# Sign weights packed two to a word, a second norm in two steps, and a rearranged last block

**Profiler page.** The page is one execution under the profiler, slowest core; times in us unless marked ns, Lnnn a source line. Parts: engine busy times, 40 slices in busy tenths (PEclk is TensorE's granted clock), DMA queues, the critical chain, the costliest instruction groups (busy, mean ns, idle before and its releaser), DMA issues.

```text
span 1914.6 us, 38141 instructions; the slowest of 8 cores (1900.8 to 1914.6 us)
## 1 busy us (share of the span) xinstructions
PE 1679.5 (88%) x15872; PEld 812.9 (42%) x15872; DVE 890.9 (47%) x1635; ACT 1324.1 (69%) x1402; POOL 121.1 (6%) x171
## 2 busy tenths in 40 slices
PE   4547789889988998989989999999999999996797
PEld 2334444444444444444444444444444444443343
DVE  7798846643564337333373331733234422124533
ACT  4667854367547865778768987789899899996120
POOL 1010001100110001000010000200001100001000
PEclk8568889999999998999999999999999999998898
DMA  9877662413341335213362142432143411233002
GB/s 266 220 223 231 181 81 57 129 51 87 80 128 45 104 67 133 74 47 105 68 163 59 57 111 68 128 90 65 57 119 96 124 48 52 65 74 80 22 3 42
DMA packets 117465, 186.70 MB, mean 98 GB/s; under 512 B 12592, under 2 KB 92464, under 8 KB 117296
## 3 DMA queue, kind: packets, MB, share of 16 engines
q1 hardware_dynamic: 103472, 133.93, 25.0%
q10 hardware_dynamic: 9216, 33.56, 6.0%
q0 software_dynamic: 4608, 16.78, 5.7%
HBM read 134.81 MB, written 49.42 MB: 96 GB/s over the span
## 4 chain that ended last, share of the span: by engine, by line
PE 64%; ACT 12%; DVE 12%; issue 8%; DMA 2%; POOL 0%; ACTq 0%; SPq 0%; DVEq 0%; POOLq 0%
PE ps_f L636 18%; PE ps_av L583 15%; PE ps_f L622 15%; PE ps_s L558 14%; ACT PT L681 5%; ACT g L696 4%; DVE stat L743 2%; ACT L681 1%; ACT L696 1%; DVE w1r L880 1%; DVE hst L849 1%; DMA w1raw<-w_in 1%; DVE y_win L771 1%; DVE w2r L897 1%; DVE xr L814 1%
## 5 line engine op out<-in xcount | busy, mean ns | idle before, releaser
L681 ACT ACTIVATE PT<-ps_s 128x1024 bf16<-128x1024 f32 (+3 forms) x1152 | 1034.2, 950 | 392.0 <-PE ps_s L558 360.6
L622 PE MATMUL ps_f<-xn2f,w1r 128*128 128x512 bf16 x2048 | 495.1, 386 | 5.8 <-DVE hst L849 2.7
L636 PE MATMUL ps_f<-w2r,g 128*128 128x512 fp8e4 x2048 | 491.1, 381 | 0.0
L583 PE MATMUL ps_av<-vt,PT 128*128 128x65 bf16 x8288 | 376.3, 196 | 77.4 <-DVE y_win L771 44.5
L849 DVE TENSOR_SCALAR hst<-ps_f,stat 128x512 f32<-128x512 f32 x256 | 207.0, 809 | 437.9 <-PE ps_f L622 372.9
L583 PEld LDWEIGHTS ps_av<-vt,PT 128*128 128x128 bf16 x8288 | 296.6, 98 | 255.4 <-issue 214.4
L558 PE MATMUL ps_s<-kq,kt 64*128 64x512 bf16 x1792 | 313.1, 392 | 27.0 <-ACT PT L681 24.0
L622 PEld LDWEIGHTS ps_f<-xn2f,w1r 128*128 128x128 fp8e4 x2048 | 186.1, 99 | 202.1 <-issue 14.0
L636 PEld LDWEIGHTS ps_f<-w2r,g 128*128 128x128 bf16 x2048 | 183.4, 98 | 178.8 <-issue 3.3
L558 PEld LDWEIGHTS ps_s<-kq,kt 64*128 64x128 bf16 x1792 | 75.3, 93 | 258.0 <-issue 135.4
L860 DVE TENSOR_TENSOR o<-ps_f,al2b 128x512 f32<-128x512 f32 x64 | 44.2, 691 | 294.2 <-PE ps_f L636 294.1
(11 more groups left out here) (54 smaller groups left out, 837.8 us busy)
## 6 DMA issues: line engine op xcount, KB each, us to landing
vt<-scr_v SPq DMA_DIRECT2D x280, 130.0 KB, 2.1
xr<-x_in SPq DMA_DIRECT2D x64, 512.0 KB, 5.5
kt<-scr_k SPq DMA_DIRECT2D x224, 128.0 KB, 2.6
w1raw<-w_in ACTq DMA_DIRECT2D x32, 512.0 KB, 6.1
out<-xr SPq DMA_DIRECT2D x32, 512.0 KB, 2.9
w2raw<-w_in ACTq DMA_DIRECT2D x32, 512.0 KB, 6.1
out<-o POOLq DMA_DIRECT2D x32, 512.0 KB, 5.6
scr_v<-xn SPq DMA_DIRECT2D x7, 1040.0 KB, 8.2
```

Source lines behind the costliest of these rows:

```text
L583: mm = pe.matmul(ps_av[:, h, 66 * qb:66 * qb + 65], PT[s % 3][:, h, P * qb:P * (qb + 1)], values[:, 65 * h:65 * h + 65], start=(kc == 0 an ...
L622: mm = pe.matmul(ps_f[b], w1r[:, hc, c, :], xn2f[w % 2][:, c, :], start=(c == 0), stop=(c == 7))
L636: mm = pe.matmul(ps_f[b], g[:, k, P * t:P * (t + 1)], w2r[:, k, 512 * dh:512 * (dh + 1)], start=(k == 0), stop=(k == 31))
L681: exp = act.activation(PT[s % 3][:, :, c0:512], ps_s[s % 2][:, :, c0:512], AF.Exp, bias=-SHIFT, scale=0.125).then_inc(s_exp, 1)
```

**Old kernel.**

| | before |
|---|---|
| time, median of 3 runs | 1913.72 us (1911.5 to 1913.94) |
| the profiled execution's own time, and its span | 1916.14 us, 1914.6 us |
| busy: TensorE / VectorE / ScalarE | 88% / 47% / 69% |
| mean granted TensorE clock, that core | 0.942 |
| bytes moved by the DMA queues | 186.70 MB |

**Task.**

```python
x = x + ln(attention(ln(x)))      # q = k = v, 16 heads of 64, causal, softmax
x = x + ln(ffn(ln(x)))
# ffn: h = gelu(x @ (alpha1 * sign(w1)).T + b1); out = h @ (alpha2 * sign(w2)).T + b2
# alpha = mean(|w|) of each row; w1 is 4096 x 1024, w2 is 1024 x 4096
# ln(v) = (v - mean) / sqrt(var + 1e-5)
```

**Patch.**

- Weights: the signs (1 byte each) of two neighbouring columns are seen as one 16-bit word. A weight tile takes 4 transposes instead of 8 and a copy of 512 words instead of a cast of 1024 elements. The matmuls then read the signs with a step of two bytes, and rows of w1, b1 and the columns of the normed block are permuted to match. All sums of absolute values go to VectorE.
- The norm step's `x1` is split: the residual in one event, the statistics of it in another (`x1s`); the planner lets tiles start earlier and lets VectorE's queue run further ahead.
- Last block: half of y's statistics are taken while attention still runs (`yhalf`); scaling and the copy after the transpose go to ScalarE; the residual stays in SBUF and is added on VectorE, followed by a plain store, where before it was stored and the result added to it by an accumulating DMA. Half of the last statistics are taken after the first half of each result.
- The planner's fallback (a piece when no step can run) stops 26 pieces short of the end of the seventh block's FFN until attention has ended.

```diff
+KEPT = 26
...
-                if at > pe + 0.1 or dve > pe + 0.5 or (w >= 2 and spot(sc_at)):
+                if at > pe + 0.1 or dve > pe + 1.3 or (w >= 2 and spot(sc_at)):
...
                 order.append(("x1", w, n % 4))
-                ready[t] = power(vector(ready[t], 3.1) + 0.1)
+                ready[t] = vector(ready[t], 1.45) + 0.1
                 stage_of[t] = 2
                 return True
...
+                order.append(("x1s", w, n % 4))
+                ready[t] = power(vector(ready[t], 1.75) + 0.1)
...
             if (turned >= i - 3 and LOAD_AT + LOAD * (i + 1) <= pe and act <= pe + GATE
-                    and (i % 2 or dve <= pe + 1.2)):
+                    and dve <= pe + 1.3):
...
+            if w == NW - 1 and 3 <= p < 7:
+                order.append(("yhalf", p - 3))
...
-        if try_piece():
+        if (av_at == NS or piece < 128 * (NW - 1) - KEPT) and try_piece():
...
-    w1r = sb("w1r", [P, 32, 8, P], SIGN)
-    w2r = sb("w2r", [P, 32, D], SIGN)
+    w1r = sb("w1r", [P, 32, 4, P, 2], SIGN)
+    w2r = sb("w2r", [P, 16, D, 2], SIGN)
+    w1w = w1r.rearrange("p h c r e -> p h (c r e)").bitcast(BF16)
+    w2w = w2r.rearrange("p k d e -> p k (d e)").bitcast(BF16)
...
-                        mm = pe.matmul(ps_f[b], w1r[:, hc, c, :],
+                        mm = pe.matmul(ps_f[b], w1r[:, hc, c // 2, :, c % 2],
...
-                                       w2r[:, k, 512 * dh:512 * (dh + 1)],
+                                       w2r[:, k // 2, 512 * dh:512 * (dh + 1), k % 2],
...
-                    for a in range(8):
+                    for a in range(4):
                         tr = pe.transpose(ps_fb[b][:, P * a:P * (a + 1)],
-                                          sw[hc % 4][:, P * a:P * (a + 1)], ident)
+                                          sww[hc % 4][:, P * a:P * (a + 1)], ident)
...
+                elif name == "xn2" and ev[1] == NW - 1:
...
+                    act.activation(xn[:, :, t, 1:P + 1].rearrange("p (c e) q -> p c e q", e=2),
+                                   xr[i % NX].rearrange("p (c q e) -> p c e q", q=P, e=2),
+                                   AF.Identity, scale=rs2[t], bias=nm2[t]
+                                   )._wait_ge(s_nm2, t + 1).then_inc(s_xn2, 1)
...
-                    if hc % 2:
-                        act.activation(sw[hc % 4], w1raw[hc % 4], AF.Abs,
-                                       accum_out=alpha1[:, hc:hc + 1]).then_inc(s_w1a, 1)
-                        act.wait_ge(s_w1a, hc // 2 + 1)
-                    act.activation(sw[hc % 4], w1raw[hc % 4], AF.Sign).then_inc(s_w1s, 1)
+                    act.activation(sw[hc % 4], w1raw[hc % 4], AF.Sign, saturate=False).then_inc(s_w1s, 1)
...
+                    if w == NW - 1:
+                        k = mark(last)
+                        last = dve.tensor_add(o2[t], o2[t], xr[TILE[("st", n)] % NX])._wait_ge(s_dv, k)
+                    last.then_inc(s_fin, 1)
...
-                    dve.tensor_copy(w1r[:, hc, :, :].rearrange("p c q -> p (c q)"), ps_fb[b], saturate=False
+                    dve.tensor_copy(w1w[:, hc, :], ps_fb[b][:, 0:512]
...
-                elif name == "w1a" and ev[1] % 2 == 0:
+                elif name == "w1a":
...
+                elif name == "fin" and ev[1] == NW - 1:
...
+                    sp.dma_start(out=out_t[n], in_=o2[t]).then_inc(s_last[t], 16)
```

More of the change, by code:

```diff
@@ L114, in try_tiles @@
     def try_tiles():
-        nonlocal pe, xn_free
-        open_ = [i for i, t in enumerate(tiles) if stage_of[t] < 4][:4]
-        for i in open_:
+        nonlocal pe, act, xn_free
+        open_ = [i for i, t in enumerate(tiles) if stage_of[t] < 5][:4]
+        for early, i in [(True, i) for i in open_ if tiles[i][0] == "st"] + [(False, i) for i in open_]:
             t = tiles[i]
@@ L124, in try_tiles @@
                 if tiles[i - 4] not in steps_done:
+                    if early:
+                        continue
                     break
                 loaded[t] = steps_done[tiles[i - 4]] + (12.0 if pe < 150 else 6.0)
+            if early and st > 1:
+                continue
             if kind == "ln1":
@@ L135, in try_tiles @@
                 at = loaded[t] if kind == "ln1" else normed[w] + 0.1
-                if at > pe + 0.1 or dve > pe + 0.5 or (w >= 2 and spot(sc_at)):
+                if at > pe + 0.1 or dve > pe + 1.3 or (w >= 2 and spot(sc_at)):
                     continue
                 order.append(("ln1s", n) if kind == "ln1" else ("ystat", w, n % 4))
-                ready[t] = power(vector(at, 1.75) + 0.1)
-                stage_of[t] = 1
-                return True
-            if st == 1 and kind == "st":
-                if loaded[t] > pe or dve > pe + 0.5 or (w >= 2 and spot(sc_at)):
+                ready[t] = power(vector(at, 1.1 if t[1] >= KCN - 4 and kind == "st" else 1.75) + 0.1)
@@ L144, in try_tiles @@
+                stage_of[t] = 3 if kind == "ln1" else 1
+                return True
+            if st == 1:
+                if loaded[t] > pe or dve > pe + 1.3 or (w >= 2 and spot(sc_at)):
                     continue
                 order.append(("x1", w, n % 4))
-                ready[t] = power(vector(ready[t], 3.1) + 0.1)
+                ready[t] = vector(ready[t], 1.45) + 0.1
                 stage_of[t] = 2
                 return True
-            if st in (1, 2):
-                if i >= 8 and (stage_of[tiles[i - 4]] < 4 or xn_free[i % 4] > pe) or dve > pe + 0.5:
+            if st == 2:
+                if dve > pe + 1.3 or (w >= 2 and spot(sc_at)):
+                    continue
+                order.append(("x1s", w, n % 4))
+                ready[t] = power(vector(ready[t], 1.75) + 0.1)
+                stage_of[t] = 3
+                return True
@@ L151, in try_tiles @@
+            if st == 3:
+                if i >= 8 and (stage_of[tiles[i - 4]] < 5 or xn_free[i % 4] > pe) or dve > pe + 1.3:
                     continue
                 order.append(("ln1a", n) if kind == "ln1" else ("xn2", w, n % 4))
-                ready[t] = vector(ready[t], 0.82) + 0.2
-                stage_of[t] = 3
+                if kind == "st" and w == NW - 1:
+                    vector(ready[t], 0.15)
+                    act = max(act, ready[t] + 0.2) + 1.0
+                    ready[t] = act + 0.2
+                else:
+                    ready[t] = vector(ready[t], 0.82) + 0.2
+                stage_of[t] = 4
@@ L155, in try_tiles @@
                 return True
             b = bank()
-            if banks[b] > pe or (i and stage_of[tiles[i - 1]] < 4):
+            if banks[b] > pe or (i and stage_of[tiles[i - 1]] < 5):
                 continue
@@ L165, in try_tiles @@
             uses[b] += 1
-            banks[b] = vector(pe + 0.2, 0.7) + 0.1
-            stage_of[t] = 4
+            if kind == "st" and w == NW - 1:
+                act = max(act, pe + 0.2) + 0.95
+                banks[b] = act + 0.1
+            else:
+                banks[b] = vector(pe + 0.2, 0.7) + 0.1
+            stage_of[t] = 5
             steps_done[t] = pe + 1.0
@@ L184, in try_prep @@
                 order.append(("w1b", i) if i < 32 else ("w2t", (i - 32) // 4, (i - 32) % 4))
-                pe += 0.55
+                pe += 0.3
                 uses[b] += 1
-                banks[b] = vector(pe + 0.2, 0.7) + 0.1
+                banks[b] = vector(pe + 0.2, 0.45) + 0.1
                 turned += 1
@@ L196, in try_prep @@
             if (turned >= i - 3 and LOAD_AT + LOAD * (i + 1) <= pe and act <= pe + GATE
-                    and (i % 2 or dve <= pe + 1.2)):
+                    and dve <= pe + 1.3):
                 order.append(("w1a", i) if i < 32 else ("w2a", (i - 32) // 4, i % 4))
-                act = max(act, pe) + (1.95 if i % 2 else 0.92)
+                act = max(act, pe) + 0.92
+                vector(pe, 1.21)
                 sign_done[i] = act + 0.1
-                if i % 2 == 0:
-                    sign_done[i] = max(sign_done[i], vector(pe, 1.21) + 0.1)
                 signed += 1
@@ L318, in value @@
             norm_done = vector(pe + 0.2, 0.95) + 0.1
+            if w == NW - 1 and 3 <= p < 7:
+                order.append(("yhalf", p - 3))
+                vector(norm_done, 0.65)
             if p == NP - 1:
@@ L383, in build_program @@
     out_t = nc.dram_tensor("out", [KCN, P, D], F32, kind="ExternalOutput").ap()
+    w1_rows = w1_in.rearrange("(c i) p d -> c (i p) d", i=2).rearrange("c (q e) d -> c e q d", e=2)
     scr_a = nc.dram_tensor("scr_a", [1, D], F32, kind="Internal").ap()
@@ L393, in build_program @@
     b2b = sb("b2b", [P, D], F32)
-    stat = sb("stat", [P, 232], F32)
+    stat = sb("stat", [P, 278], F32)
     taken = [0]
@@ L407, in build_program @@
     nb3 = [col(1) for _ in range(4)]
+    nm2 = [col(1) for _ in range(4)]
+    bnl = [col(12) for _ in range(4)]
     rden = col(8).rearrange("p (h q) -> p h q", h=2)
-    w1r = sb("w1r", [P, 32, 8, P], SIGN)
```

(114 more changed lines are left out.)

19 lines of the change are left out of this document (4 added, 15 removed).

**Effect.** Faster: a run takes 1.6% less time than it did.

| | before | changed |
|---|---|---|
| time, median | 1913.83 us (4 runs, 1911.5 to 1915.03) | 1882.06 us (4 runs, 1879.98 to 1886.18) |
| ratio, 95% interval | | 0.9838 (0.9819 to 0.9857) |
| span of the profiled execution, slowest core | 1914.6 us | 1880.3 us |
| busy: TensorE / VectorE / ScalarE | 1679.5 / 890.9 / 1324.1 us | 1666.8 / 870.6 / 1294.9 us |
| mean granted TensorE clock, slowest core | 0.942 | 0.958 |

31.8 us less; 1878 us, from 1850 to 1904, had been forecast.

A forecast was written before the change was run, and what follows sets the result against it. VectorE was taken to bound the weight stage, and the last block's uncovered norm and tail the end. Savings 20 + 8 + 3 + 2 + 4 = 37 us, less 1 us for worse fits, gave 1878 us, range 1850 to 1904.

The forecast's parts named there:

- Weight stage: Weight stage: cheaper copies less added sums take about 10 us off VectorE; with shorter waits 20 us, DMA engines nearly full.
- Attention of the last block: Attention before the gap: 23 us of TensorE work moves out, but ScalarE is at 46.91 of 51 us; about 8 us.
- The gap between attention's end and the last block's FFN: Last block's norm: VectorE loses scaling, copies and half statistics but gets kept pieces' evacuations; 3 us less, plus 2 for clock.
- The clock behind the gap: Behind the last block's norm chain: 2 us less at a low clock.
- The tail: After the last matmul: half of the statistics done and a plain store instead of the accumulating one; 4 us less.
- The way to the other side: Second layer: signs read at a two-byte step halve the matmul rate, 450 us more, about 2330 us; chance of slower 0.11.

The follow-up runs named there:

- the words alone: Against the kernel before: only the 16-bit words and all sums on VectorE, with planner costs for them; norm step and end as before; 1895.56 us, ratio 0.9886.

**Why the prediction was right, and where its terms were off.**

The kernel became 31.8 us faster (ratio 0.9838, 0.9819 to 0.9857), for 36 forecast, and the direction and the largest term held. That the total came so close is in part luck: one term did not come, and a gain that was not forecast took its place.

The main cause is VectorE's shorter work on a weight tile. The words and the sums moved with them, without the rest of the change, took 19.8 us off (0.9886, 0.9845 to 0.9927). The same sums moved without the words cost 31.3 us (1.0166, 1.0146 to 1.0186). So with all the sums on VectorE the words are worth 51 us, give or take some 9 by the intervals, and 64 evacuations of 1218 ns that became copies of 417 ns are 51 us of VectorE. With every second sum left on ScalarE the words took 22.7 us off (0.9881), as much as with all sums moved: the words carry the gain, and moving the sums added nothing that these runs show. Halved transposes, and the planner's new costs for them, came with the words and were not run apart from them; in the kernel before, TensorE's idle time ahead of those transposes was mostly ended by VectorE's casts (lines 880 and 897), by its rows from 0 to 420 us:

```profile
L648 PE MATMUL ps_f<-ident,xn2f 128*128 128x128 bf16 x256 | 29.7, 291 | 11.1 <-DVE w1r L880 6.0 <-ACT xn2f L709 3.8 <-DVE kq L797 1.2
...
L658 PE MATMUL ps_f<-ident,xn2f 128*128 128x128 bf16 x256 | 23.2, 245 | 11.5 <-DVE w2r L897 6.8 <-DVE w1r L880 4.6
```

- Weight stage, 20 us forecast: 19.8 us measured. The copy was put at 0.4 to 0.5 us and took 0.417. The forecast counted 10 us off VectorE, left the other 10 to shorter waits and named the DMA engines as the next bound. With the sums split between ScalarE and VectorE as before, which takes another 39 us from VectorE and gives ScalarE 32 passes back, the kernel was as fast, within the intervals, as with the words alone (ratios 0.9881 and 0.9886), and the DMA share between 100 and 150 us was 0.92, with the words alone 0.93. That fits the bound named, though no run took the loads away; and it was the words that made it one, for in the kernel before the loads stood at 0.73, which is not nearly as full as VectorE's 47.80 of 50 us. In the changed kernel, with other work laid into that stretch, it was 0.67, so there the loads aren't shown to be the bound.
- The Trainium skill, "VectorE: DVE Perf Modes", section "What auto-detection actually checks", says that the engine takes a doubled mode if every tensor is 16-bit with step one. The traces agree: a copy of 1024 16-bit elements took 687 ns, of 512 elements 417 ns, while a cast of 1024 to one byte took 1218 ns. Seeing two signs as one word halved the elements and also left the slow form.
- Attention of the last block, from which 26 pieces were held back, 8 us forecast: it ended 7.6 us earlier than in the same kernel with no pieces kept (1714.2 against 1721.8 us). ScalarE works 32.59 of the last 33 us, so holding back more pieces could not shorten that stretch.
- The gap between attention's end and the last block's FFN, 3 us for a shorter chain of the norm and 2 us for the clock: neither came. The gap was 27.2 us and became 28.7 us. The step that failed is that less work on VectorE shortens the chain by as much as the forecast needed. Planning the norm in two events made the gap 1.2 us longer (27.5 to 28.7 us, the end as before). The new end with no pieces kept, which takes some 8 us of scaling, copies and half statistics from VectorE (an estimate from its rows: four tiles at 0.81, 0.69 and 0.68 us, less small additions), made it only 1.8 us shorter (28.7 to 26.9 us). The kept pieces, which put their evacuations and last norms on VectorE in between, took the 1.8 us back. ScalarE needed 1311 and 1020 ns for the scaling and the copy, where VectorE had needed 812 and 686 ns; that this is what ate the saving is read from the timeline, no run moved the two passes alone.
- The clock behind the gap: the stretch at 1.2 GHz did shrink, from 30.7 us (1758.2 to 1788.9 us) to 6.8 us (1751.5 to 1758.3 us), but it came late, after TensorE had stood again while the last two tiles were scaled and copied. So 5.2 us of it lie on the last FFN, which starts at 1753.07 us, for 3.8 us before (from 1785.14 us), on the slowest core of each: the first seven matmuls took 3.15 us, and from its first to its last matmul this FFN took 115.8 us, before 115.2 us (medians of the cores).

The scaling and the copy of the last block on VectorE before, and on ScalarE in the changed kernel:

```profile
L824 DVE TENSOR_SCALAR xn<-xr,stat 128x1024 bf16<-128x1024 f32 x4 | 3.2, 812 | 0.0
...
L832 DVE COPY xn2f<-ps_f 128x1024 bf16<-128x1024 bf16 x4 | 2.7, 686 | 2.4 <-PE ps_f L608 2.4
```

```profile
L745 ACT ACTIVATE xn<-xr,stat 128x1024 bf16<-128x1024 f32 x4 | 5.2, 1311 | 19.3 <-DVE stat L872 19.3
...
L752 ACT ACTIVATE xn2f<-ps_f 128x1024 bf16<-128x1024 bf16 x4 | 4.1, 1020 | 1.6 <-PE ps_f L649 1.6
```

The timeline of the changed kernel's gap, a tile through ScalarE and the start of the last FFN:

```profile
1748.19 1.30 ACT L745 ACTIVATE xn<-xr,stat 128x1024 bf16<-128x1024 f32 x1
...
1749.63 0.61 PE L649 MATMUL ps_f<-ident,xn 128*128 128x128 bf16 x8 [1.54 <-ACT xn L745]
1749.66 1.33 ACT L745 ACTIVATE xn<-xr,stat 128x1024 bf16<-128x1024 f32 x1 [0.17 <-DVE stat L872]
...
1750.88 2.04 ACT L752 ACTIVATE xn2f<-ps_f 128x1024 bf16<-128x1024 bf16 x2
1751.13 0.73 PE L649 MATMUL ps_f<-ident,xn 128*128 128x128 bf16 x8 [0.89 <-ACT xn L745]
...
1753.07 3.15 PE L663 MATMUL ps_f<-xn2f,w1r 128*128 128x512 bf16 x7 [1.20 <-ACT xn2f L752]
```

ScalarE's passes on the last two tiles stand one behind the other, and TensorE waits 1.54, 0.89 and 1.20 us for them.

- The tail, 4 us forecast: 3.1 us (from the last matmul to the end 14.1 us before and 11.0 after, medians of the cores).
- Counted as nothing, the norm step in two events: it put attention 16 us further ahead by the fifth block, where the wait of attention's values for y had fallen from 22.3 to 7.8 us between 480 and 980 us, and half of that was given back by the eighth block. By time its net worth is within the intervals (0.9843 without it, 0.9838 with it).
- All terms together, by the median span of the eight cores, one part put in after the other: the words and sums 17.1 us, the norm in two events 7.2, the new end with no pieces kept 6.0, the kept pieces 5.3, in all 35.6 us (1905.4 to 1869.8 us; 31.8 us by the time of the slowest core). Two kernels that were planned alike up to the seventh block differed by 3 to 5 us in medians of the cores up to there, so only the first part stands far clear of that scatter. The norm in two events, not forecast, stands in for the gap's gain, which did not come.
- The way to the other side, that signs at a step of two bytes halve the second layer's rate: the mean of its matmuls was 381 ns in both kernels, and at the end one followed another every 0.218 us, before 0.223 us. It cost nothing.

**What to carry to other kernels.**

Price an evacuation by its form, not by its bytes or elements alone: viewing narrow data as 16-bit words for a transpose and copy can win more than the halved count says, and it pays where VectorE is the full engine of the stage, up to the next bound, here the loads. Filling a gap with kept work pays only what the stage it came from can give up, here 7.6 us for 23 us of moved matmuls (104 at 0.218 us), because the next engine was nearly as full. Moving a step of a short serial chain to an idle engine gains less than the work it takes off the first one, if the idle engine needs longer for it: here 1.8 us of some 8.

**What the runs showed of the hardware that was not expected.**

- ScalarE's scaling pass of 128x1024 from SBUF took 1311 ns, its sign pass of the same size 1055 ns. The scaling pass reads in the permuted order and takes a scale and a bias for each row, the sign pass does neither; no run parts the two.
- The weight stage's time does not follow VectorE's load evenly: 39 us more of it, without the words, cost 31.3 us, while 39 us less of it, with the words, changed nothing that these runs can tell (ratios 0.9886 and 0.9881).
